# Layer one of a two-layer Flamingo block: new order of the steps on TensorE, ScalarE, VectorE and SP, and the second norm scaled on GpSimd

## What was changed

The steps of layer one's `body0` are put in another order on TensorE, ScalarE, VectorE and SP. On GpSimd `scale_rows` replaces four small steps by two and then writes (x - mean) * rstd in one operation for each half of a unit; it does so for the first norm, which GpSimd scaled before too, and for the second, which ScalarE scaled before. GpSimd also adds the residual before the second norm instead of after it. Two of TensorE's bank waits name other semaphores, and one more pair of units is written out ahead of the loop.

```diff
-            for u in range(-2, 2):
+            for u in range(-2, 4):
                 body(u, u % 2)
-            with eng.Fori(1, UNITS // 2 - 2) as i:
+            with eng.Fori(2, UNITS // 2 - 2) as i:
...
 # SP
                 if exists(u + 2):
+                    place_keys(0, u + 2)
                     store_context(u + 2, par)
-                    place_keys(0, u + 2)
...
 # GpSimd
+            def scale_rows(sem, v, mean_var, var_eps, rstd_, src, dst, used, ready):
+
+                step = Steps(g, sem, v, 2)
+                step(g.tensor_tensor(var_eps[:, :], mean_var[:, :, 1], eps[:, :], ALU.add))
+                step(g.tensor_tensor(rstd_[:, :], var_eps[:, :], half_neg[:, :], ALU.pow))
+                step.end()
+                wait(g, used, v)
+                apart(g)
+                for t in range(2):
+                    ins = g.tensor_scalar(dst[:, t, :], src[:, t, :], mean_var[:, t, 0:1], rstd_[:, t:t + 1],
+                                          ALU.subtract, ALU.mult)
+                ins.then_inc(ready, 1)
...
             def body0(u, par):
                 if exists(u + 2):
-                    norm(0, u + 2)
-                    apply_norm(u + 2, par)
-                if exists(u - 1):
-                    second_norm(0, u - 1)
+                    lower_norm(u + 2, par)
                 if exists(u + 1):
                     residual(0, u + 1, 1 - par)
+                if exists(u - 1):
+                    lower_second_norm(u - 1, 1 - par)
...
 # ScalarE
+                copy_pT(q, u, 0)
                 copy_oT(q, u - 1)
-                copy_pT(q, u, 0)
                 copy_pT(q, u, 1)
                 small_exp(u - 2)
                 copy_xcT(u + 2, par)
-                apply_second_norm(0, u - 1, lambda t: xr[1 - par][:, t, 0:D], lambda t: xr[1 - par][:, t, D:2 * D])
                 copy_pT(q, u, 2)
                 exp_quad(q, u + 1, 0)
                 keys(0, u + 2)
+                queries(0, u + 2)
                 copy_pT(q, u, 3)
+                exp_quad(q, u + 1, 1)
                 copy_x1T(u - 1)
-                exp_quad(q, u + 1, 1)
                 exp_quad(q, u + 1, 2)
-                queries(0, u + 2)
+                exp_quad(q, u + 1, 3)
                 copy_v(q, u + 2, par)
-                exp_quad(q, u + 1, 3)
...
 # VectorE
                 router_onehot(u - 2)
+                max_quad(q, u + 1, 0)
+                max_quad(q, u + 1, 1)
                 if exists(u - 1):
                     wait(v, scattered[1 - par], 16 * (u - 2 + par))
                     add_residual(0, u - 1, 1 - par, xr[1 - par][:, :, 0:D])
                     second_stats(0, u - 1, xr[1 - par])
-                max_quad(q, u + 1, 0)
-                max_quad(q, u + 1, 1)
                 max_quad(q, u + 1, 2)
+                max_quad(q, u + 1, 3)
                 router_rank(u - 2)
                 router_place(u - 2, par)
-                max_quad(q, u + 1, 3)
                 normalise(q, u)
...
 # TensorE, queries_keys, router_logits and router_rank
-                        since((v - 4, route["rank_steps"], 6 * (v - 4) + 2), (v - 3, q["x_mid_ready"], v - 2),
-                              (v - 1, q["qk_ready"], v))
+                        since((v - 3, q["x_mid_ready"], v - 2), (v - 1, q["qk_ready"], v))
...
-                    since((w + 3, q["qk_ready"], w + 4), (w - 1, route["rank_steps"], 6 * w))
+                    since((w - 1, route["rank_steps"], 6 * (w - 1) + 2), (w + 3, q["qk_ready"], w + 4))
...
-                    since((w + 1, s[0]["x_mid_ready"], w + 2))
+                    since((w + 4, s[0]["qk_ready"], w + 5), (w + 1, s[0]["x_mid_ready"], w + 2))
...
 # TensorE, body0
                 router_logits(u - 2)
+                transpose_probs(q, u, 0)
                 transpose_heads(0, u - 1)
-                transpose_probs(q, u, 0)
+                scores(0, u + 1, 1 - par)
+                weigh_values(q, u, par, 0)
+                transpose_probs(q, u, 1)
                 output(0, u - 1)
-                scores(0, u + 1, 1 - par)
-                transpose_probs(q, u, 1)
                 transpose_in(0, u + 2, par)
-                weigh_values(q, u, par, 0)
-                weigh_values(q, u, par, 1)
-                router_rank(u - 2)
                 transpose_probs(q, u, 2)
                 subtract_max(q, u + 1, 0)
                 queries_keys(0, u + 2, par)
+                weigh_values(q, u, par, 1)
                 transpose_probs(q, u, 3)
+                router_rank(u - 2)
                 subtract_max(q, u + 1, 1)
+                subtract_max(q, u + 1, 2)
+                subtract_max(q, u + 1, 3)
                 normed_transpose(0, u - 1, lambda t: xr[1 - par][:, t, D:2 * D])
-                subtract_max(q, u + 1, 2)
                 weigh_values(q, u, par, 2)
                 weigh_values(q, u, par, 3)
                 values(u + 2, par)
-                subtract_max(q, u + 1, 3)
```

More of the change, by code:

```diff
@@ L588, in deviation, with norm, lower_norm, lower_second_norm @@
                 step.end()
[L590 to L593, removed]
+            def norm(v):
+                g.wait_ge(s[1]["vec_ln"], 4 * v + 4)
+                deviation(s[1]["pool_ln"], v, mv, vare, rstd, shift)
+            def scale_rows(sem, v, mean_var, var_eps, rstd_, src, dst, used, ready):
[9 more added lines that the diff above has]
+                ins.then_inc(ready, 1)
+            def lower_norm(v, par):
+                g.wait_ge(s[0]["vec_ln"], 4 * v + 4)
+                scale_rows(s[0]["pool_ln"], v, mv, vare, rstd, xin[par], xn, s[0]["xc_in_psum"], s[0]["xn_ready"])
+            def lower_second_norm(v, par):
+                g.wait_ge(s[0]["vec_ln2"], 4 * v + 4)
+                scale_rows(s[0]["pool_ln2"], v, mvb, vareb, rstdb, xr[par][:, :, 0:D], xr[par][:, :, D:2 * D],
+                           s[0]["x1T_in_psum"], s[0]["xn2_ready"])
             def residual(layer, v, par):
@@ L603, in residual, with second_norm @@
                     .then_inc(q["residual_ready"], 1)
[L605 to L618, removed]
+            def second_norm(u):
+                g.wait_ge(s[1]["vec_ln2"], 4 * u + 4)
+                deviation(s[1]["pool_ln2"], u, mvb, vareb, rstdb, shiftb)
             def body0(u, par):
                 if exists(u + 2):
-                    norm(0, u + 2)
-                    apply_norm(u + 2, par)
-                if exists(u - 1):
-                    second_norm(0, u - 1)
+                    lower_norm(u + 2, par)
                 if exists(u + 1):
                     residual(0, u + 1, 1 - par)
+                if exists(u - 1):
+                    lower_second_norm(u - 1, 1 - par)
                 if exists(u - 2):
@@ L669, in hidden_norm @@
                 if exists(v):
-                    second_norm(1, v)
+                    second_norm(v)
             def hidden_length(v):
@@ L716, in body1 @@
                 if exists(u + 4):
-                    norm(1, u + 4)
+                    norm(u + 4)
                 pad_row(u + 3)
```

## What the kernel has to compute

```python
def reference(x, ctx_1024, mask_BxS2_bf0, g_xattn, g_ffn, ...):
    x = x + jnp.tanh(g_xattn[0]) * _L0_xattn_ref(_layernorm(x), ctx_1024, ctx_1024, ...)   # 16 heads of 8
    x = x + jnp.tanh(g_ffn[0])   * _L0_ffn_ref(_layernorm(x), ...)      # router: top 1 of 8 experts
    x = x + jnp.tanh(g_xattn[1]) * _L1_xattn_ref(_layernorm(x), ctx_1024, ctx_1024, mask, ...)
    x = x + jnp.tanh(g_ffn[1])   * _L1_ffn_ref(_layernorm(x), ...)      # 16 soft experts
    return x

def _L0_xattn_ref(query, key, value, ...):
    q, k, v = query @ Wq + bq, key @ Wk + bk, value @ Wv + bv           # 16 heads
    attn = softmax(q k^T / sqrt(8))       # within 64 tokens, masked by blocks of 32
    return (attn v) @ Wo + bo

def _L0_ffn_ref(x, ...):
    logits = x @ Wr + br                  # 8 experts
    idx, gate = argmax(logits), softmax(logits)[idx]
    ...                                   # gelu(x @ W1[idx] + b1) @ W2[idx] + b2, times gate
```

## The kernel as it stood

| | |
|---|---|
| time, median of 3 | 1830.91 us (1830.05 to 1834.38) |
| the profiled execution | 1831.28 us, span 1829.5 us |
| TensorE busy over the span | 1655.8 us (91%) |
| VectorE | 1187.9 us (65%) |
| ScalarE | 1082.9 us (59%) |
| GpSimd | 1185.3 us (65%) |

### Its profile

The page is one execution under the profiler, slowest core; times in us unless marked ns, Lnnn a source line. Parts: engine busy times, 40 slices in busy tenths (PEclk is TensorE's granted clock), DMA queues, the critical chain, the costliest instruction groups (busy, mean ns, idle before and its releaser), DMA issues.

```text
span 1829.5 us, 51011 instructions
## 1 busy us (share of the span) xinstructions
PE 1655.8 (91%) x15960; PEld 1420.3 (78%) x15961; DVE 1187.9 (65%) x3926; ACT 1082.9 (59%) x2727; POOL 1185.3 (65%) x1713
## 2 busy tenths in 40 slices
PE   6999998994888678999999999999999999999996
PEld 4777776773888657887888888888888888888885
DVE  3556565554444335677777777777778777777785
ACT  4666666662544345666666666666666666666654
POOL 4445454443244346787778778777877877788685
PEclk9998998886999879999999999999999999999998
DMA  3221212133344200000000000000000000000000
GB/s 82 85 68 52 69 52 68 52 94 98 104 123 119 69 27 13 16 14 18 13 19 16 16 19 13 17 15 19 16 15 19 13 17 15 19 16 10 8 7 9
DMA packets 93412, 70.18 MB, mean 38 GB/s; under 512 B 13968, under 2 KB 89008, under 8 KB 93232
## 3 DMA queue, kind: packets, MB, share of 16 engines
q1 hardware_dynamic: 85504, 53.73, 9.9%
q0 software_dynamic: 5120, 12.62, 2.1%
q10 hardware_dynamic: 2608, 1.59, 0.4%
HBM read 35.87 MB, written 23.63 MB: 33 GB/s over the span
## 4 chain that ended last, share of the span: by engine, by line
PE 52%; DVE 21%; issue 11%; another core or an unknown queue 7%; POOL 3%; SPq 2%; DMA 1%; ACT 1%; DVEq 1%; POOLq 0%; ACTq 0%
PE s_bank L1733 7%; PE po L1559 6%; PE s_bank L1735 6%; PE s_bank L1734 6%; PE tb L1544 5%; DVE halves L1350 5%; DVE qkv L1339 3%; PE s_bank L1524 3%; PE s_bank L1675 2%; PE po L1687 2%; PE m L1498 2%; PE s_bank L1871 2%; PE m L1585 2%; DVE mx L1293 1%
## 5 line engine op out<-in xcount | busy, mean ns | idle before, releaser
L709 POOL TENSOR_TENSOR qkv<-qkv,scaled 128x384 f32<-128x384 f32 x480 | 494.9, 1031 | 174.8 <-ACT scaled L943 145.3
L943 ACT ACTIVATE scaled<-s_bank,wg 128x384 f32<-128x384 f32 x448 | 256.8, 582 | 128.0 <-PE s_bank L1735 126.5
L1733 PE MATMUL s_bank<-proj_hi,hn_hi 128*128 128x384 f32 x896 | 330.3, 369 | 1.1 <-DVE qkv L1339 0.7
L1339 DVE SCALAR_TENSOR_TENSOR qkv<-s_bank,wg,qkv 128x384 f32<-128x384 f32 x448 | 273.9, 611 | 57.5 <-PE s_bank L1735 44.6
L1734 PE MATMUL s_bank<-proj_lo,hn_hi 128*128 128x384 f32 x896 | 301.6, 337 | 0.0
L1735 PE MATMUL s_bank<-proj_hi,hn_lo 128*128 128x384 f32 x896 | 301.0, 336 | 0.0
L821 ACT ACTIVATE pT<-tb 128x512 f32<-128x512 f32 x256 | 152.7, 596 | 196.2 <-PE tb L1544 125.2
L1733 PEld LDWEIGHTS s_bank<-proj_hi,hn_hi 128*128 128x128 f32 x896 | 168.5, 188 | 15.3 <-ACT scaled L943 6.0
L1734 PEld LDWEIGHTS s_bank<-proj_lo,hn_hi 128*128 128x128 f32 x896 | 169.2, 189 | 2.9
L1544 PE MATMUL tb<-ident,prob 128*128 128x128 f32 x1024 | 165.4, 286 | 4.4 <-ACT pT L821 4.4
L1735 PEld LDWEIGHTS s_bank<-proj_hi,hn_lo 128*128 128x128 f32 x896 | 168.4, 188 | 0.0
(11 more groups left out here) (282 smaller groups left out, 3872.2 us busy)
## 6 DMA issues: line engine op xcount, KB each, us to landing
xs<-sorted_in SPq DMA_DIRECT2D x72, 128.5 KB, 2.1
kx<-kT SPq DMA_DIRECT2D x256, 32.0 KB
sorted_out<-yo SPq DMA_DIRECT2D x72, 64.0 KB, 1.7
xin<-in_x SPq DMA_DIRECT2D x32, 128.0 KB
cin<-in_ctx SPq DMA_DIRECT2D x32, 128.0 KB
ctx_cols<-xcT SPq DMA_DIRECT2D x32, 128.0 KB
w<-in_L_ffn_W SPq DMA_DIRECT2D x16, 256.0 KB, 3.8
xcT<-ctx_cols SPq DMA_DIRECT2D x32, 128.0 KB, 2.1
```

Source lines behind the costliest of these rows:

```text
L709: g.tensor_tensor(into, into, scaled[m % SCALED][:, 0:cols], ALU.add).then_inc(dense_added, 1)
L943: ins = act.activation(into, bank[:, 0:3 * D], ACT.Copy, scale=wg[v % 4][:, 1, k:k + 1])
L1339: v.scalar_tensor_tensor(out=acc, in0=bank[:, 0:3 * D], scalar=wg[w % 4][:, 0, k:k + 1], in1=acc, op0=ALU.mult, op1=ALU.add).then_inc(dens ...
L1733: pe.matmul(bank[:, 0:cols], hi[:, tile], of(proj_hi), start=True, stop=False)
```

## Timing with the edit

The kernel now needs 2.7% more time.

| | time, median (lowest to highest) | ratio to before, 95% interval |
|---|---|---|
| before | 1830.94 us (1827.35 to 1834.56) | |
| after | 1881.00 us (1869.39 to 1888.51) | 1.0268 [1.0244, 1.0293] |

The loss lies in layer one's attention and router. Taken from the starts of ScalarE's copy of the second norm's transpose over 22 units in the middle, a unit took 12.88 us before and 14.43 us after; 32 units at 1.55 us more are 50 us, as much as the medians differ.

A forecast was written before the change was run, and what follows sets the result against it. The prediction took TensorE as the bound, busy 90.83 of 100 us. Removing three waits (12 us) and a higher clock (14 us) together gave 26 us, hence 1805 us, range 1778 to 1829 us.

The forecast's parts named there:

- every operand is ready before TensorE reaches it: Following layer one's new step lists, TensorE never waits for operands; tightest are projections after context copy and rank after query copy.
- the wait of the head transposes for the copy of the values: On TensorE in layer one, 7.1 us in 300 us, claimed to go because router's logits and first probability transposes stand between.
- The issue gaps in the values: TensorE's 15.5 us of issue in 300 us in the values, belonging to no semaphore and expected to stay.
- the two small waits: TensorE's output projection for router's logits (1.4 us) and input transpose for the norm (0.4 us), both claimed to go.
- The clock: TensorE at 2.4 GHz throughout would win the stage up to 41 us; a third, 14 us, was counted.
- The prediction's rival: ScalarE 0.5 us late for rank or projections each unit: 16 us lost, clock gain eaten, 1847 us; slower overall given 0.09.
- the three waits: TensorE's head transposes, output projection and input transpose stop waiting: 8.9 us of 300, 12 us of the stage's 414.
- the 26 us that were forecast: Total gain forecast for the stage: 12 us from TensorE's waits and 14 us from its clock.

## Afterwards

### Why the prediction was wrong

**The main cause.** The prediction was 1805 us, the measurement 1881 us. In each unit of 256 tokens GpSimd scatters the tokens' rows to DRAM with two indirect DMAs. In the microseconds after it begins one, TensorE's signals reach the other engines late, up to 2.4 us here. The new order puts the signal of the values (the matmuls that project v) into that stretch, and ScalarE's copy of the values and behind it TensorE's transposes of the attention heads hang on it. In the stretch from 100 to 400 us TensorE waited 43.2 us for that copy in 20 units, 2.16 us each. With plain stores by SP in place of the scatter (rows then unsorted, work of the same size) the new kernel took 1788.7 us and that wait was gone. With the head transposes moved behind the scores it took 1835.6 us, with the signals as late as before. With the scatter held back until the values were signalled it took 1853.0 us.

**The step that failed: every operand is ready before TensorE reaches it.** The prediction followed the new lists with durations and let each consumer start when its producer's work ends. It let the wait of the head transposes for the copy of the values vanish, because the router's logits (0.61 us) and a block of transposes (0.60 us) stand between. It did not say that the subtraction of the last maximum, 0.48 us in the trace of before, had stood there and moves away, so the distance hardly grows. With signals on time it is enough: without the scatter the copy began 0.12 us after the values, and TensorE did not wait. With the scatter the signal came 2.20 us late, and the 0.8 us copy began 2.3 us after the values.

**The trace of before held the sign, unread.** The prediction made nothing of the wait of VectorE's reciprocal, which follows the weighing of the values by the probabilities:

```profile
DVE rden L1077 <- remote: 77.7, 22, 3.6
```

These are 77.7 us in 22 units, put down to nothing that the trace of that kernel showed. In the unit after 249 us the wait was 3.58 us; the weighing ended 1.48 us before its signal came, and that part is the lateness. Nor was it off the path by the profile: of the chain of work that ended last, 14.2% from 100 to 400 us stand as "another core or an unknown queue", though one core was at work.

**The issue gaps in the values belonged to the scatter.** The prediction let 15.5 us in 300 us stay, as gaps in TensorE's issue that no semaphore ends. They went in the new kernel and also in the old one without the scatter. They were what the scatter cost in the old order, where it began 0.5 us before the last two weighings and was over, signals included, by the end of the values. One unit of the old kernel:

```profile
249.17 1.10 POOL L632 DMA_INDIRECT sorted_in<-xr,posi  x1 [2.08 <-DVE posi L1142]
...
249.65 1.13 PE L1559 MATMUL po<-vb,pT 128*64 128x18 f32 x32
...
250.60 0.45 PE L1498 MATMUL m<-wv,xcT 128*64 128x64 f32 x8
...
251.45 0.37 PE L1498 MATMUL m<-wv,xcT 128*64 128x64 f32 x4 [0.40 <-issue]
...
252.21 0.36 PE L1498 MATMUL m<-wv,xcT 128*64 128x64 f32 x4 [0.39 <-issue]
```

The old kernel without it took 1821.0 us, only 8 us less, since another wait (for VectorE's reading of the rank, 18.2 us in 300 us) took its place.

**Why it moved.** The new order does the router's rank later, after the copy of the queries; VectorE's positions come later with it, and the scatter starts on them. In one unit of the old kernel it began at 249.17 us, 3.4 us before the end of the values at 252.58 us; in one of the new kernel at 253.22 us, 0.8 us before their end at 254.02 us.

**Of the two small waits one is shown to go.** The output projection's wait for the router's logits (1.4 us in 300 us) and the input transposes' wait for the norm (0.4 us) were to go, since scores and weighing now come ahead of them. Neither is in the new kernel's list, but there both steps stand behind the long wait for the copy. Without the scatter, where that wait is gone, the output projection's wait stayed away but for 0.6 us in one unit, while the input transposes waited 2.0 us in 10 units for the norm. So the forecast held for the first and is not shown for the second.

**The clock.** The prediction counted 14 us from a higher clock. The new kernel was granted 0.87 to 0.90, no more than the 0.90 of before. TensorE stands still for 2.16 us in a unit, and a slow stretch can follow, where four transposes took 1.12 us against 0.69 in the unit before. Without the scatter, and with the head transposes later, the grant was 1.00 from 200 to 300 us. So the higher clock hung on the step that failed. That it would have been worth 14 us is not shown: with the head transposes later, and the grant at 1.00, the kernel still took 1835.6 us, as the scores then took 1.77 us where they took 1.05 us without the scatter.

**The way to the other side was another.** The prediction's rival had ScalarE late for the projections and the router's rank, 0.5 us a unit. The projections waited 2.5 us in 300 us for the context copy, 0.12 us a unit; the rank did not wait. The rival's price of 1847 us is also not the sum of its words: 16 us lost and the clock's 14 us not gained make 1835 us out of 1805 us; 1847 us drops the gain from the three waits too.

**The sum.** Idle time of TensorE is 27.2 us in 300 before and 49.7 after; with units of 12.88 and 14.43 us that is 1.17 and 2.39 us a unit, 1.22 us more: the wait of 2.16 us came, and some 0.7 us of issue gaps and 0.3 us of the old wait for the copy went. Its busy time rose from 11.71 to 12.04 us a unit, which no run here takes apart. Together this is 1.55 us, 50 us in 32 units. With plain stores in both, the new order takes 0.982 of the old one's time, 32 us less: there the new order is the better one, and the scatter turned the sign. That 32 us is near the 26 us that were forecast is luck, since the old order's largest wait there, the 18.2 us for the rank, was no term of the prediction.

**GpSimd's slower scaling is not the cause.** On GpSimd, difference times deviation took 0.80 us for half a unit where value times deviation plus shift took 0.45. With the old formula back, and all else new, the kernel took 1873.0 us, within the range of the new kernel's runs (1869.4 to 1888.5 us), and the wait for the copy stayed at 2.11 us a unit.

**What stays open.** Whether TensorE's work or only its message is held. In the new kernel three late signals came 59 ns apart, though their work takes up to 0.6 us each by the timeline, which speaks for the message. But TensorE's own issue stalled as well in the old kernel's values, and in the scores when the head transposes or the scatter came later. Why an indirect DMA does this was not tried. The exchange of the scatter changed two things, the engine that issues and the indirect addressing; a plain store issued by GpSimd was not run, so which of the two matters is open. The Trainium skill, "SBUF — State Buffer", section "SBUF: two separate sides", says that at SBUF's ports TensorE never waits on anyone. The new kernel's trace does not speak against it, as its matmuls kept their spacing in the timeline (32 in 1.13 us and 16 in 0.68 us) while their signals were late. In the old kernel the 16 matmuls of the values took from 250.60 to 252.57 us, and no run here shows whether a port had a part in that. The Trainium skill, "Perfetto Trace Analysis", section "DMA Instruction — SWDGE (GPSIMD)", says that the recorded time of such a DMA is the making of its descriptors and not the transfer. The trace agrees: the first instruction of the scatter is recorded from 253.22 to 254.34 us, and the packets of its queue begin at 254.92 us.

### What to carry to other kernels

A wait that the profile puts down to "remote" on a chip with one core at work is to be explained before an order is changed: compare the time of the signal with the end of the work that raises it. A step list followed by durations alone misses signals that come late. By these runs, a GpSimd indirect DMA should begin where TensorE's next handoffs have more slack than about 2 us, or the consumer should stand further back; the second took back 45 us here and left the scores' issue held up. After any reorder, ask which transfer starts at another moment and which handoff it now meets.

### What the runs showed of the hardware

- TensorE's signals were up to 2.4 us late in the microseconds after the start of an indirect DMA on GpSimd (200 of 213 over 0.15 us late, against 87 of 2923 otherwise); around layer two's gather too, where signals of the scores came 1.8 us late. With plain stores of the same rows by SP instead, ScalarE's copy started 0.12 us after its values.
- TensorE's issue stalled in the same microseconds: the 16 matmuls of the values took 1.97 us in the old kernel, with two gaps of 0.4 us, and 0.68 us in the new one, where they began only 0.1 us after the scatter.
- On GpSimd, a 128x128 operation on two scalars per row took 0.80 us as subtract and multiply, and 0.45 us as multiply and add.
